# Moving the making of the spectral matrices from ahead of the recurrence into its second step

**Profiler page.** How to read it: one execution, slowest core, us unless ns; L and a number is a source line. 1 busy time by engine, 2 the same in 40 slices (tenths; PEclk the granted TensorE clock), 3 DMA queues, 4 the chain that set the end, 5 groups by cost and what they waited for, 6 DMA issues and landing times.

```text
span 224.0 us, 2760 instructions; the slowest of 8 cores (222.7 to 224.0 us)
## 1 busy us (share of the span) xinstructions
PE 210.6 (94%) x946; PEld 171.3 (76%) x946; DVE 142.6 (64%) x296; ACT 93.7 (42%) x152; POOL 34.8 (16%) x58
## 2 busy tenths in 40 slices
PE   5779999998899999999999999999999999999990
PEld 3548888996578888888888888888888888888880
DVE  3549797788897945880549526933592367026983
ACT  3648678706952138115532165016501651036051
POOL 4010000000023330322005100400040002001274
PEclk9758999999999999999999999999999999999999
DMA  5999999814001141245302370341026102300023
GB/s 129 242 325 331 337 323 344 259 60 139 3 0 61 35 153 35 65 129 149 130 0 94 116 165 5 94 155 33 0 84 172 29 8 88 97 0 0 0 93 142
DMA packets 20424, 25.89 MB, mean 116 GB/s; under 512 B 1973, under 2 KB 11445, under 8 KB 20154
## 3 DMA queue, kind: packets, MB, share of 16 engines
q1 hardware_dynamic: 20258, 25.58, 37.2%
q10 hardware_dynamic: 152, 0.14, 0.2%
HBM read 18.89 MB, written 6.82 MB: 115 GB/s over the span
## 4 chain that ended last, share of the span: by engine, by line
PE 79%; DVE 7%; DMA 4%; POOL 3%; issue 2%; ACT 2%; SPq 1%; POOLq 1%; DVEq 0%
PE psum L487 75%; DMA x_tile<-x 4%; POOL y_late L1318 1%; PE psum L559 1%; PE psum L454 1%; PE psum L561 1%; DVE u_lo L991 1%; DVE u_lo_o L991 1%; DVE u_lo_c L991 1%; PE psum L560 1%; SPq L397 1%; POOL y_rstd L1289 1%; ACT u_hi_o L707 1%; POOL x_rstd L1289 1%; DVE m_lo L1168 1%
## 5 line engine op out<-in xcount | busy, mean ns | idle before, releaser
L1289 POOL TENSOR_TENSOR x_rstd<-x_ve,minus_half 128x1 f32<-128x1 f32 x16 | 13.7, 858 | 55.0 <-DVE x_ve L936 55.0
L1289 POOL TENSOR_TENSOR h_rstd<-h_ve,minus_half 128x1 f32<-128x1 f32 x8 | 4.8, 597 | 104.1 <-DVE h_ve L936 104.1
L982 DVE TENSOR_TENSOR left_lo<-xn,left_hi 128x512 fp32r<-128x512 f32 x6 | 4.1, 691 | 24.4 <-ACT left_hi L725 24.4
L733 ACT CAST left_hi<-gate_c 128x512 fp32r<-128x512 f32 x6 | 3.7, 623 | 33.2 <-DMA gate_c<-blocks_h 33.2
L766 ACT COPY psum<-bias_all 128x512 f32<-128x512 f32 x28 | 16.5, 591 | 0.9
L487 PE MATMUL psum<-w_hi,left_hi 128*128 128x512 f32 x60 | 16.6, 393 | 0.0
L487 PE MATMUL psum<-w_hi,left_lo 128*128 128x512 f32 x60 | 16.5, 391 | 0.0
L487 PE MATMUL psum<-u_hi,left_hi 128*128 128x512 f32 x56 | 15.4, 394 | 1.1 <-ACT u_hi L707 1.1
L487 PE MATMUL psum<-w_lo,left_hi 128*128 128x512 f32 x60 | 16.2, 392 | 0.0
L487 PE MATMUL psum<-u_lo,left_hi 128*128 128x512 f32 x56 | 15.1, 391 | 0.0
L487 PE MATMUL psum<-u_hi,left_lo 128*128 128x512 f32 x56 | 15.1, 391 | 0.0
(11 more groups left out here) (173 smaller groups left out, 493.3 us busy)
## 6 DMA issues: line engine op xcount, KB each, us to landing
w_lo_raw<-w SPq DMA_DIRECT2D x2, 1024.0 KB, 16.2
stage<-spectrum SPq DMA_DIRECT2D x2, 1024.0 KB, 18.4
u_lo_raw<-u SPq DMA_DIRECT2D x2, 1024.0 KB, 20.5
x_tile<-x SPq DMA_DIRECT2D x7, 256.0 KB, 4.8
xn<-blocks_x SPq DMA_DIRECT2D x24, 64.0 KB, 2.4
blocks_h<-gate_io SPq DMA_DIRECT2D x6, 256.0 KB, 2.0
gate_c<-blocks_h SPq DMA_DIRECT2D x24, 64.0 KB, 2.1
blocks_x<-xn SPq DMA_DIRECT2D x6, 256.0 KB, 2.1
```

The lines of the kernel that those rows point to most:

```text
L733: act.copy(*operand_views(left_hi[0], "h", t)).then_inc(h_hi_ready, 1)
L982: dve.tensor_sub(*lo_views(left_lo[side], left_hi[side], "x", t)).then_inc(x_lo_ready, 1)
L1289: pool.tensor_tensor(r[:, t, :], ve[:, t, :], minus_half[:], ALU.pow).then_inc(ready, 1)
```

**Old kernel.**

| What | Before |
|---|---|
| Time, median of 3 runs | 225.76 us (225.54 to 226.77) |
| Profiled execution, its own time | 225.75 us |
| Span of the profiled core (slowest of 8) | 224.0 us (222.7 to 224.0) |
| TensorE matmul, busy | 210.6 us (94%) x946 |
| VectorE, busy | 142.6 us (64%) x296 |
| ScalarE, busy | 93.7 us (42%) x152 |
| Chain that ended last, TensorE's share | 79% |
| VectorE's low part of half a weight, 128x1024 | 1.21 us each |
| ScalarE's high part of half a weight, 128x1024 | 1.05 us each |
| TensorE waits for the high part of the last slices of w_c | until 11.76 us |
| Mean rate of the DMA engines, 20 to 25 us | 351 GB/s |

**Task.**

```python
def lstm(input_seq, w, u, bias):                  # 8 steps, gates i, f, o and candidate
    x_proj = einsum('sbi,ih->sbh', input_seq, w) + bias
    def step((h, c), xp_t):
        g = xp_t + h @ u
        i, f, o = split(sigmoid(g[:, :3 * H])); cand = tanh(g[:, 3 * H:])
        c = f * c + i * cand
        h = o * tanh(c)
        return (h, c), h
    return scan(step, zeros, x_proj)

def ffn(x, w_freq_real, w_freq_imag, bias):
    x_freq = fft(x, axis=-1)
    y_freq = einsum('bnd,do->bno', x_freq, complex(w_freq_real, w_freq_imag))
    return real(ifft(y_freq, axis=-1)) + bias

x = input_seq                                     # 8 x 1024 x 512, float32
x = x + layernorm(lstm(layernorm(x), w, u, bias))
x = x + layernorm(ffn(layernorm(x), w_freq_real, w_freq_imag, bias))
```

**Patch.** The input weights and then all state weights are loaded ahead of the spectrum and the basis, each by halves with a semaphore of its own. TensorE takes the candidate gate of steps 0 and 1 together, slice by slice, with blank products in three places, then the other input products, and goes on to h(1) at once. The spectrum is loaded behind the weights; both of its halves are folded by VectorE at the end of step 1, in place in the buffers that it was loaded into. G is made in step 2 after the state products of C, I and F, M after step 3's input products of C, I and F. The input of step 2 is turned by TensorE, the x2 of step 0 by blocks. The feed-forward parts of steps 0 to 2 come in steps 3 to 5 of the loop, and the five late ones stay at the end. The inputs of steps 5 to 7 get a buffer of their own, where the basis was.

```diff
-    X_ORDER = [(0, C), (1, C), (0, I), (0, O), (1, I), (1, F), (1, O)]
+    X_ORDER = [(0, C), (1, C), (0, I), (1, I), (0, O), (1, O), (1, F)]
...
-        return F if (t, g) == (0, C) else g
+        return {C: F, I: Y_BANK, O: X2_BANK}[g] if t == 0 else g
...
-        X_RING, X2_RING, Y_RING = 5, 3, 2
-        x_tile = sb("x_tile", [P, X_RING - 1, D])
+        X_FIRST, X2_RING, Y_RING = 4, 3, 2
+        x_tile = sb("x_tile", [P, X_FIRST, D])
...
-            stage = [sb(f"stage{r}", [P, KC, 512], F32, loading) for r in range(2)]
             bias_row = sb("bias_row", [4, H], F32, loading)
             bias_hi = sb("bias_hi", [4, H], F32R, loading)
             bias_lo = sb("bias_lo", [4, H], F32R, loading)
             pick = sb("pick", [4, 4, P], F32R, loading)
+        with ExitStack() as folding_rows:
+            stage = [sb(f"stage{r}", [P, KC, 512], F32, folding_rows) for r in range(2)]
+            real_sum = sb("real_sum", [P, D], F32, folding_rows)
+            edge = sb("edge", [P, 2, D], F32, folding_rows)
...
+            m_sin = sb("m_sin", [P, 2, HALF], F32, making_g)
...
-        turned_by_dma = {("x", t) for t in range(2, T)}
+        turned_by_dma = {("x", t) for t in range(3, T)}
         turned_by_dma |= {("h", t) for t in range(1, T - 1)}
-        turned_by_dma |= {("x2", t) for t in range(1, T - 1)}
+        turned_by_dma |= {("x2", t) for t in range(T - 1)}
...
-        WARM_PRODUCTS = 5
+        WARM_PRODUCTS = 6
...
+                if t > X_FIRST:
+                    sp.wait_ge(m_done, KC)
...
+            def load_piece(load, n):
+
+                ks, place = pieces(load)[n], raw_of[load[0]][load[1]]
                 source = (w if load[0] == "w" else u).rearrange("(k p) n -> p k n", p=P)
                 column = COLUMN_OF_GATE[load[1]] * H
-                if load == ("u", O):
-                    sp.wait_ge(f_lo_ready, KC)
-                if load == WEIGHTS[0]:
-                    for k in range(KC):
-                        sp.dma_start(place[:, k, :], source[:, k, column:column + H]).then_inc(first_loaded[k], 16)
-                else:
-                    sp.dma_start(place[:], source[:, :, column:column + H]).then_inc(weight_loaded[load], 16)
+                loaded = first_loaded[n] if load == WEIGHTS[0] else weight_loaded[load, n]
+                sp.dma_start(place[:, ks, :], source[:, ks, column:column + H]).then_inc(loaded, 16)
+
...
             load_x(0)
+            load_x(1)
             load(("w", C))
-            load_x(1)
             load(("w", I))
+            load_x(2)
             load(("w", O))
+            load(("w", F))
+            for g in U_GATES:
+                load(("u", g))
+            load_x(3)
             load_spectrum(0)
             sp.dma_start(edge[0:1], spectrum_edge).then_inc(edge_loaded, 16)
-            load(("w", F))
             load_spectrum(1)
             sp.dma_start(t_hi_raw[:], basis_hi).then_inc(basis_hi_loaded, 16)
             sp.dma_start(t_lo_raw[:], basis_lo).then_inc(basis_lo_loaded, 16)
-            load(("u", C))
-            load_x(2)
-            load(("u", I))
-            load(("u", F))
-            load_x(3)
-            load(("u", O))
-            write_blocks("x", 2)
-            read_blocks("x", 2)
-            sp.wait_ge(m_done, KC)
+            load_x(4)
+            write_blocks("h", 1)
+            read_blocks("h", 1)
+            write_blocks("x", 3)
+            read_blocks("x", 3)
+            sp.wait_ge(edge_placed, 1)
             sp.dma_start(ffn_bias_all[:], ffn_bias.partition_broadcast(P)).then_inc(ffn_bias_loaded, 16)
-            load_x(X_RING - 1)
-            for t in range(1, T - 1):
+            write_blocks("h", 2)
+            read_blocks("h", 2)
+            write_blocks("x", 4)
+            read_blocks("x", 4)
+            for t in range(X_FIRST + 1, T):
+                load_x(t)
+            write_blocks("x2", 0)
...
+            def c_products(t, k, last=False):
+
+                bank = psum[:, bank_of(t, C), :]
+                hi, lo = left_hi[t], left_lo[t]
+                wait_split_hi(("w", C), k)
+                add_to(bank, hi[:, k, :], w_hi[C][:, k, :])
+                pe.wait_ge(x_lo_ready, t + 1)
+                add_to(bank, lo[:, k, :], w_hi[C][:, k, :])
+                wait_split(("w", C), k)
+                return add_to(bank, hi[:, k, :], w_lo[C][:, k, :], last=last and t == 0)
+
+            def first_c_parts():
+
                 pe.wait_ge(bias_ready, SPREAD_ORDER.index(C) + 1)
                 pe.wait_ge(first_half_hi_ready, 1)
-                for k in range(KC):
-                    if k == KC // 2:
-                        pe.wait_ge(x_hi_ready, 1)
-                    wait_split_hi(load, k)
-                    add_to(bank, hi[:, k, :], w_hi[C][:, k, :])
-                    if 0 < k:
-                        wait_split(load, k - 1)
-                        add_to(bank, hi[:, k - 1, :], w_lo[C][:, k - 1, :])
-                pe.wait_ge(x_lo_ready, 1)
-                for k in range(KC):
-                    if k == KC // 2:
-                        turn_x(1)
-                    add_to(bank, lo[:, k, :], w_hi[C][:, k, :])
-                wait_split(load, KC - 1)
-                add_to(bank, hi[:, KC - 1, :], w_lo[C][:, KC - 1, :], last=True).then_inc(x_done, 1)
+                pe.wait_ge(x_hi_ready, 1)
+                c_products(0, 0)
+                turn_x(1)
+                c_products(0, 1)
+                pe.wait_ge(seeded[C], 1)
+                pe.wait_ge(x_hi_ready, 2)
+                c_products(1, 0)
+                c_products(1, 1)
+                spread_bias(I)
+                c_products(0, 2)
+                spread_bias(O)
+                c_products(1, 2)
+                spread_bias(F)
+                c_products(0, 3, last=True).then_inc(x_done, 1)
+                c_products(1, 3, last=True).then_inc(x_done, 1)
...
+            def fill(products, bank):
+                for _ in range(products):
+                    blank_products(bank)
...
+            def make_g():
+
+                pe.wait_ge(t_hi_ready, 1)
+                pe.wait_ge(t_lo_ready, 1)
+                for j in G_ORDER:
+                    g_chunks(j, (OPENING, 0))
+                for j in G_ORDER:
+                    g_chunks(j, (1, KC - 1)).then_inc(g_done, 1)
+
+            def make_m():
+
+                for pair in (G_ORDER[:2], G_ORDER[2:]):
+                    for d in pair:
+                        m_chunks(d, (OPENING, 0))
+                    for d in pair:
+                        m_chunks(d, (1, KC - 1)).then_inc(m_done, 1)
+
             pe.wait_ge(blank_ready, 1)
-            blank_products(C).then_inc(banks_opened, 1)
-            for _ in range(WARM_PRODUCTS):
-                blank_products(Y_BANK)
+            for bank in (C, I, O):
+                mm = blank_products(bank)
+            mm.then_inc(banks_opened, 1)
+            fill(WARM_PRODUCTS, H_BANK)
             pe.wait_ge(pick_ready, 1)
             pe.wait_ge(bias_hi_ready, 1)
             pe.wait_ge(bias_lo_ready, 1)
-            for g in SPREAD_ORDER:
-                spread_bias(g)
+            spread_bias(C)
             pe.wait_ge(ident_ready, 1)
             turn_first_x()
-            first_x_part()
-            x_part(1, C)
+            fill(3, H_BANK)
+            first_c_parts()
+            fill(5, X_BANK)
             x_part(0, I)
+            x_part(1, I)
             x_part(0, O)
-            x_part(1, I)
-            x_part(1, F)
+            turn_x(2)
             x_part(1, O)
             turn_h0()
-            pe.wait_ge(x_lo_ready, 2)
-            pe.wait_ge(t_hi_ready, 1)
-            pe.wait_ge(t_lo_ready, 1)
-            for chunk in (OPENING, 0):
-                for j in G_ORDER[:-1]:
-                    g_chunks(j, (chunk,))
-            for j in G_ORDER[:-1]:
-                g_chunks(j, (1,))
-            for j in G_ORDER[:-1]:
-                g_chunks(j, (KC - 1,)).then_inc(g_done, 1)
-            pe.wait_ge(h_lo_ready, 1)
-            g_chunks(G_ORDER[-1], (OPENING, 0, 1, KC - 1)).then_inc(g_done, 1)
-            for pair in (G_ORDER[:2], G_ORDER[2:]):
-                for d in pair:
-                    m_chunks(d, (OPENING, 0))
-                for d in pair:
-                    m_chunks(d, (1, KC - 1)).then_inc(m_done, 1)
+            x_part(1, F)
             for t in range(1, T):
-                h_part(t, C)
-                h_part(t, I)
-                h_part(t, F)
-                if 2 < t <= T - LATE:
-                    feed_forward(t - 1)
+                for g in (C, I, F):
+                    h_part(t, g)
+                if t == 2:
+                    make_g()
                 h_part(t, O)
                 if t < T - 1:
...
                     x_part(t + 1, C)
-                    if t == 2:
-                        feed_forward(t - 1)
                     x_part(t + 1, I)
                     x_part(t + 1, F)
-                    if t == 1:
```

(302 more changed lines are left out.)

80 lines of the change are left out of this document (29 added, 51 removed).

**Effect.** New time over old: 0.9834, so faster.

The changed kernel takes 222.25 us (median of 5, 221.75 to 222.41), the kernel before beside it 225.63 us: ratio 0.9834, 95% interval 0.9816 to 0.9852. The time falls by 3.4 us where 7 were forecast; the measured 222.25 us lies just inside the upper end of the range, 222.5 us.

The account below looks back on a forecast made before the run. TensorE was taken to bound the kernel, with time won only where it runs slowly or waits ahead of step 2. 3.7 us in h(1) plus 3.8 at the start, less perhaps 0.5, gave 218.8 us, range 215.8 to 222.5.

Parts of the forecast that it names:

- first term: In h(1), 3.7 us are lost because VectorE and ScalarE split u's weights beside the making of G and M.
- the 3.5 to 4 us credited to the start: Start: of 5.3 us lost, 3.5 to 4 won back by blank products and two steps' products per slice.
- the sum: Whole kernel: 3.7 us from h(1) plus 3.8 from the start, 7.5 us, less perhaps 0.5 for new waits.
- The loss: At the start, input products and turns stand between 9.01 and about 34.2 us where 19.9 us would do: 5.3 us lost.
- The five blanks: At the start, five blank products were expected to cost 1.15 us, one reason to credit only 3.5 to 4 us.
- 0.5 us of new waits: Step 1's folding between pieces of the recurrence, and block transposes queued behind 12 MB of loads, cost perhaps 0.5 us.
- The strongest way to lose: Basis copies and folds delay h(1)'s parts and f's chunks; TensorE waits about 4 us in steps 1 and 2; 228 us.

**Why the prediction was right on h(1) and wrong on the start.**

**The main cause of the gain is h(1), the state products of step 1.** Before, they took 14.7 us where 48 products at 0.23 us need 11.0: ScalarE idled 6.66 us in front of its first part of M with u's F and O gates behind it, VectorE made O's low parts after M's last, and TensorE waited. After the change M is made a step later, h(1) takes 11.0 us on every core, and step 2's input products start at 45.3 us with G and M's 13.3 us still to come, where they started at 61.9 with G and M done: 3.3 us. Step 2's input is now turned on TensorE within that stretch, and the first x2 no longer is later on, about 0.45 us with the change of operands. So the state products of the last step start 3.7 us earlier in the median (187.8 instead of 191.5 us), as much as h(1) gained; what else changed on TensorE, its turns and the start, evens out. On the slowest core what stands behind TensorE's last product took 6.4 us instead of 6.0, and its span fell by 3.3 us, the time by 3.4. The prediction's first term, 3.7 us lost in h(1) because u is split beside the making of G and M, was right in place and size; that ScalarE's and VectorE's steps for M stand ahead of these splits in their queues was found afterwards. It rests on three runs more. With the splits merely put ahead of M's unfolding, and M left where it was, h(1) fell to 11.0 us but a wait of 5.6 us came up behind it and the kernel took 1.9% longer than before. With ScalarE's and VectorE's work on M left out and TensorE's products of M kept, h(1) fell to 11.7 us and the time by 1.2%. With 5.8 us of idle work put ahead of u's splits in the changed kernel, h(1) went back to 14.6 us and the kernel to 1.0% above the old one. Moving G and M away frees both the splits and step 1's gates; freeing the splits alone did not do, and the gates alone were not tried.

**Wrong: the 3.5 to 4 us credited to the start.** That the time still fell within the range stated, 215.8 to 222.5 us, is owed to the range's width: half of the sum did not come. The start gave nothing: the input gate's products begin at 19.7 us instead of 19.3, and the stage after the input products of steps 0 and 1 at 34.35 us instead of 33.87 (medians), with the turn of step 2's input, about 0.45 us, new in between. Two steps of the reckoning failed, and a third would have.

- The loss, the time of the 84 input products and turns less what they need at 0.23 us each, was read from the slowest core alone, where it was 5.3 us. Its granted clock was one half from 10 to 15 us, as on one other core; on the six others it was 1.00. Its input gate's products began at 20.4 us, and at 19.3 us in the median. Some 1 us of the loss was that core's.
- The candidate gate's 24 products were thought to need their own time and the data. In the changed kernel they begin earlier (8.3 to 9.0 us instead of 10.2 in the median) and run at the full rate from 11 us at the latest, but three bias spreads that stood ahead of the gate in the kernel before, where TensorE still waited 1.1 us behind them, now stand between its slices, each 0.66 us from start to start and about 0.8 with the change of operands, and five blank products of 1.15 us follow. On the slowest core all weights of that gate were split by 13.8 us; from there to 20.46 us TensorE did 3.6 us of blank and bias work that was not waiting for anything. The five blanks had been priced, the spreads not. With the blanks out, h(1) started 0.8 us earlier; with two spreads moved ahead as well, 1.3 us earlier, less than their length, and products then ran at the slow rate for longer at the beginning.
- An earlier start was counted in full but for 0.5 us of new waits. The state products of step 2 need h(1)'s state, which is turned through memory. With the blanks out three cores waited 0.6 to 0.9 us for it, and at the state products of the last step 0.2 of the 0.8 us was left; with the spreads moved as well, 0.8 of the 1.3.

**Right: nothing new waits.** 0.5 us had been set aside for the folding and the block transposes in steps 1 and 2. On the slowest core TensorE's waits after the change are 1.5 us for the first memset and 0.2 us for a low part. The margin is thin: the last low part of u is done at 43.4 us and wanted at 45.2, the high part of h(1)'s turned state is ready 0.7 us before h(2) begins (0.2 us on another core), and f's last low part is done at 65.9, 0.6 us after G has begun with the halves that were folded first, which last some 3.8 us.

**The strongest way to lose,** stalls of 4 us in steps 1 and 2, did not come; the run with the idle work shows what it would have cost once VectorE is late.

**What to carry to other kernels.**

When an engine's products slow down, look at what stands ahead of their operands in the queues of the engines that prepare them: a queue that waits for another's first result also holds everything behind it. Putting that work behind the operands is not enough where the next stage writes the buffers that it uses: the wait then comes up there. Test the reorder alone before the large move. Take the size of a start-up loss from all cores, and price each filler product and each small one that moves out of a stretch with waits into a fed one. Follow an earlier start to the next operand that comes back through memory before counting it as won.

**What the runs showed of the hardware.**

- GpSimd can hold VectorE back whole. A tensor_scalar (here a subtract-and-multiply by two per-partition values), 128x512 float32, takes 0.54 us; beside two successive GpSimd memsets of 1.8 us it took 3.7 us on all cores and ended 0.3 us after the second. The Trainium skill, SBUF — State Buffer, Who interferes with whom, says that where VectorE runs in a mode that uses two ports, which a tensor_scalar can enter, whichever issues first gets the shared ports for the whole instruction and the other fully blocks; the trace agrees, and shows the block lasting over two of them.
- A wait of 2.55 us in the midst of full work was followed, on that core, by a granted clock of 0.53 for six us (0.56 on a second core, 0.79 on a third), and h(1) took 17.0 us. The five cores with the same idle work ahead of u's splits that kept the full clock did it in 14.6 us. In the run with VectorE's unfolding cut, two waits of 1.1 and 0.9 us within 3 us were followed by a granted clock of 0.50 from 57 to 60 us on the profiled core, and by a fall on five others; on two cores the clock stayed at 1.00.
- At the start products of 512 columns can stand 0.43 us apart or more though the profile gives the granted clock as 1.00: from 7.56 to 10.2 us in the changed kernel on three of eight cores, and until 13.4 us on one core of the run with the spreads moved. The spacing tells the rate there, the clock row does not.
- Around a pair of products of 4 rows that stands between products of 128 rows, four starts in a row follow one another at 0.32 to 0.33 us instead of 0.23 (13.73 to 15.04 us in the changed kernel), also the one between the two of 4 rows. Where eight products of 4 rows stand together, in the kernel before, they follow at 0.23 us.
